# Shared scores-and-u products in batch 1, half-precision low products in batch 0's up, and alternating order of high and low products

### Which function is being tuned?

```python
def attn(x, w_attn, w_o):            # x: 8 x 512 x 256, window W = 128
    q, k, v = split(x @ w_attn.T);  q = q / W
    # each block of 128 queries sees its own block of keys and the one before it
    keep = (ti >= tjb) & (ti <= tjb + W) & (tjb != -1)
    sim = where(keep, einsum('bwie,bwje->bwij', bq, bk2), 0.0)
    return (square(relu(sim)) @ bv2) @ w_o.T

def ffn(x, w1, w2, w3):              # w1, w2: 704 x 256, w3: 256 x 704
    quantize = lambda w: clip(round(w / (mean(abs(w)) + 1e-8)), -1, 1)
    hidden = sigmoid(x @ quantize(w1).T) * (x @ quantize(w2).T)
    return hidden @ quantize(w3).T

x = x + attn(layernorm(x), w_attn, w_o)
x = x + ffn(layernorm(x), w1, w2, w3)
```

### What was edited?

- Batch 1 computes its scores and `u` as batches 2 to 7 do: for token blocks 2 and 3, one product gives the scores and `u` of the block together (`scores_and_u`), 512 and 384 columns wide; DVE and ACT treat these blocks one by one. The counts of the semaphores for `u` of blocks 2 and 3 now start at batch 1.
- Batch 0's up takes its low products in f16 too, from `w12T_16` and `x2T_lo16`. ACT writes `w12T_16` itself, right behind `w12T`, from the same PSUM bank; POOL's copies `copy_w12` and the wait for them go.
- In up and down, chunks with an odd number do the low products first and the high ones behind them. Chunk 5 of down has one part only.

```diff
--- before.py
+++ after.py
@@ -169,7 +169,7 @@
         u3_hi_ready, u23_lo_ready = sem("u3_hi_ready"), sem("u23_lo_ready")
         x_hi_ready, x_lo_ready = sem("x_hi_ready"), sem("x_lo_ready")
         x2_hi_ready, x2_lo_ready = sem("x2_hi_ready"), sem("x2_lo_ready")
-        w12_copied, w3_copied = sem("w12_copied"), sem("w3_copied")
+        w3_copied = sem("w3_copied")
         waits_alone = sem("waits_alone")
 
         block = ctx.enter_context(nc.Block())
@@ -201,7 +201,6 @@
             return [(above3[:, k, c * P:(c + 1) * P], below3[:, k, c * P:(c + 1) * P])
                     for c, k in (divmod(i, KD) for i in range(lo, hi))]
 
-        COPIES12 = [(lo, min(lo + 4, nb12)) for lo in range(0, nb12, 4)]
 
         def bank_of(b, stage, h):
 
@@ -410,7 +409,7 @@
                 x_hi, x_lo = xT_of(b)
                 bk = a_take(b, UV if j == 2 else SC, 1, need=ZT)
                 if j == 3:
-                    pe.wait_ge(u23_lo_ready, (b - 2) * 2 + 1)
+                    pe.wait_ge(u23_lo_ready, (b - 1) * 2 + 1)
                 js = slice(j * P, (j + 1) * P)
                 three(bk[:, (j - 2) * P:512], [(x_hi[:, k, js], x_lo[:, k, js], zw_hi[:, k, j * P:], zw_lo[:, k, j * P:])
                                                for k in range(KD)]).then_inc(a_full, 1)
@@ -423,9 +422,9 @@
 
                     bk = a_take(b, YA, h, need=UV)
                     pe.wait_ge(at_lo_ready, b * 2 + h + 1)
-                    if h == 1 and not (isinstance(b, int) and b < 2):
-
-                        pe.wait_ge(u23_lo_ready, (b - 1) * 2)
+                    if h == 1 and not (isinstance(b, int) and b == 0):
+
+                        pe.wait_ge(u23_lo_ready, b * 2)
                     for i in (2 * h, 2 * h + 1):
                         terms = []
                         for j in ([i - 1] if i else []) + [i]:
@@ -445,8 +444,6 @@
                         pe.wait_ge(a_drained, turn_of(b, X2T, B - 1) + 2)
                     else:
                         pe.wait_ge(x2_lo_ready, b * KD)
-                    if not (isinstance(b, int) and b == 0):
-                        pe.wait_ge(w12_copied, len(COPIES12))
                 again = not (isinstance(b, int) and b == 0 and n < 2)
                 if again:
                     if n == 1:
@@ -454,15 +451,18 @@
                     else:
                         pe.wait_ge(gate_ready, b * NU + n - 1)
                 chunks = [n, HC + n] if n < HC else [2 * HC]
-                first = isinstance(b, int) and b == 0
-                for w, part, lows in ((w12T, x2T_hi, 0), (w12T, x2T_lo, 1) if first else (w12T_16, x2T_lo16, 1)):
+                halves = [(w12T, x2T_hi), (w12T_16, x2T_lo16)]
+                if n % 2 == 1:
+
+                    halves.reverse()
+                for q, (w, part) in enumerate(halves):
                     for g, c in enumerate(chunks):
-                        if again and lows == 0 and g == 1 and n != 1:
+                        if again and q == 0 and g == 1 and n != 1:
 
                             pe.wait_ge(hid_ready, b * NU + n - 1)
                         for k in range(KD):
                             last = pe.matmul(up_bank[n % 2][g][:, :], w[:, k, c, :], part[:, k, :],
-                                             start=(lows == 0 and k == 0), stop=(lows == 1 and k == KD - 1))
+                                             start=(q == 0 and k == 0), stop=(q == 1 and k == KD - 1))
                 last.then_inc(up_full, 1)
 
             def down(b, n, tokens=range(NB)):
@@ -479,6 +479,9 @@
 
                     pe.wait_ge(hid_hi_ready, b * (NU + 1) + NU + 1)
                 parts = [(hid_hi[:, n, :], w3T), (hid_lo[:, n, :], w3T_16)] if n < HC else [(tail_st[:, :], w3T)]
+                if n % 2 == 1 and n < HC:
+
+                    parts.reverse()
                 for q, (part, w) in enumerate(parts):
                     for j in tokens:
                         if n == 0 and q == 0 and j % 2 == 0 and not (isinstance(b, int) and b == 0):
@@ -555,12 +558,14 @@
             attend(0)
             pe.wait_ge(ternary_ready, 4)
             turn_ternary((2,))
-            u_products(1)
+            u_first(1)
+            scores_and_u(1, 2)
             pe.wait_ge(tails_ready, 2)
             turn_ternary(range(3, len(FILLS12)))
             pe.wait_ge(total_ready, 3)
             turn(0, X2T, xn2, xn2_ready)
-            scores(1)
+            scores_first(1)
+            scores_and_u(1, 3)
             up(0, 0)
             up(0, 1)
             attend(1, (0,))
@@ -703,8 +708,11 @@
                     lo, hi = fill_range(n)
                     dst = w12T[:, :, :, :].rearrange("p k c q -> p (k c q)") if n < len(FILLS12) else \
                         w3T[:, :, :].rearrange("p c d -> p (c d)")
-                    act.activation(dst[:, lo * P:hi * P], FILL_BANKS[n][:, 0:(hi - lo) * P], ACT.Copy)\
-                       .then_inc(prep_drained, 1)
+                    last = act.activation(dst[:, lo * P:hi * P], FILL_BANKS[n][:, 0:(hi - lo) * P], ACT.Copy)
+                    if n < len(FILLS12):
+                        dst = w12T_16[:, :, :, :].rearrange("p k c q -> p (k c q)")
+                        last = act.activation(dst[:, lo * P:hi * P], FILL_BANKS[n][:, 0:(hi - lo) * P], ACT.Copy)
+                    last.then_inc(prep_drained, 1)
 
             def abs_sums(col, c, n, rows):
 
@@ -748,14 +756,13 @@
             z_high(1, (0,))
             squares(0, 1)
             z_high(1, (1,))
-            drain_ternary((0,))
+            drain_ternary((0, 1, 2))
             u_high(1, (0,))
-            drain_ternary((1, 2))
-            u_high(1, (1,))
-            drain_ternary((3, 4))
-            x2_high(0, (0,))
-            drain_ternary((5,))
-            x2_high(0, (1,))
+            u_high_behind_scores(1, 2)
+            drain_ternary((3,))
+            x2_high(0)
+            drain_ternary((4, 5))
+            u_high_behind_scores(1, 3)
             squares(1, 0)
             gates(0, 0)
             gates(0, 1)
@@ -929,7 +936,7 @@
                 if j == 2:
                     dve.wait_ge(a_hi, highs_of(b, UV, B - 1) + 2)
                 else:
-                    dve.wait_ge(u3_hi_ready, b - 1)
+                    dve.wait_ge(u3_hi_ready, b)
                 dve.tensor_tensor(u_lo[:, j, :], a_bank[1][:, 2 * P:], u_hi[:, j, :].bitcast(F32), ALU.subtract)\
                    .then_inc(u23_lo_ready, 1)
 
@@ -944,7 +951,7 @@
 
             def x2_low(b):
                 for k in range(KD):
-                    low(b, X2T, k, x2T_hi[:, k, :], (x2T_lo if isinstance(b, int) and b == 0 else x2T_lo16)[:, k, :])
+                    low(b, X2T, k, x2T_hi[:, k, :], x2T_lo16[:, k, :])
 
             def mask(b, h):
                 dve.wait_ge(a_full, turn_of(b, SC, B - 1) + h + 1)
@@ -1070,11 +1077,14 @@
             thresholds(2)
             norm2(0, 0, False)
             norm2(0, 1, False)
-            u_low(1)
+            u_low(1, (0,))
+            u_low_behind_scores(1, 2)
+            mask_block(1, 2)
             first_stats(2)
             x2_low(0)
             mask(1, 0)
-            mask(1, 1)
+            u_low_behind_scores(1, 3)
+            mask_block(1, 3)
             moments(2, stats1, stats1_done, mv1, mv1_ready)
             dve.wait_ge(thr_ready, 5)
             compare(above3[:, :, 0:H], w3_n[:, :, :], thr, 2, ALU.is_gt)
@@ -1234,14 +1244,6 @@
 
                 pool.tensor_copy(w3T_16[:, c0:c1, :], w3T[:, c0:c1, :].bitcast(F32)).then_inc(w3_copied, 1)
 
-            def copy_w12(ns):
-
-                pool.wait_ge(prep_drained, len(FILLS12))
-                flat, flat16 = (w[:, :, :, :].rearrange("p k c q -> p (k c q)") for w in (w12T, w12T_16))
-                for n in ns:
-                    lo, hi = COPIES12[n]
-                    pool.tensor_copy(flat16[:, lo * P:hi * P], flat[:, lo * P:hi * P].bitcast(F32)).then_inc(w12_copied, 1)
-
             pool.memset(ident[:, :], 0.0).then_inc(zeroed, 1)
             pool.memset(neg_half[:, :], -0.5).then_inc(zeroed, 1)
             pool.memset(ones[:, :], 1.0).then_inc(zeroed, 1)
@@ -1294,7 +1296,6 @@
             pool.wait_ge(prep_drained, N_FILLS)
             copy_w3(4, HC)
             inv_std2(1, (1,))
-            copy_w12(range(len(COPIES12)))
             hid_low(0, 2)
             hid_low(0, 3)
 
```

### Where does the old version spend its time?

One profiled execution on the slowest core, in us unless ns is written; L12 is line 12 of the kernel. 1 busy time (PEld: TensorE's weight loads), 2 busy tenths in 40 slices (PEclk: granted clock), 3 DMA queues, 4 the chain that ended last, 5 costly groups with the idle time before them and its releaser, 6 DMA issues.

```text
span 229.2 us, 4477 instructions
## 1 busy us (share of the span) xinstructions
PE 224.7 (98%) x1434; PEld 182.7 (80%) x1434; DVE 185.3 (81%) x395; ACT 126.3 (55%) x232; POOL 122.3 (53%) x145
## 2 busy tenths in 40 slices
PE   7999999999999999999999999999999999999995
PEld 7898898888977798758977798768977798768574
DVE  2799999789899979699879989799879936684353
ACT  1479466643755745555455745564465744464461
POOL 1720777689628741574436942574437822565350
PEclk9999999999999999999999999999999999999999
DMA  6993432000315040603023040603033040200202
GB/s 192 336 309 112 162 110 77 0 6 5 86 31 155 1 92 3 183 0 70 22 60 123 0 92 0 183 0 83 8 74 109 0 94 0 93 4 0 92 0 92
DMA packets 17661, 17.54 MB, mean 77 GB/s; under 512 B 1136, under 2 KB 17392, under 8 KB 17648
## 3 DMA queue, kind: packets, MB, share of 16 engines
q1 hardware_dynamic: 17104, 16.85, 26.1%
q10 hardware_dynamic: 544, 0.52, 0.7%
HBM read 7.41 MB, written 4.19 MB: 51 GB/s over the span
## 4 chain that ended last, share of the span: by engine, by line
PE 95%; DMA 2%; DVE 1%; SPq 0%; issue 0%
PE a_bank L348 36%; PE up L464 35%; PE d_bank L489 17%; DMA wat<-in_L_attn_w_attn_dram 2%; PE up L348 1%; PE d_bank L512 1%; PE up L512 1%; PE a_bank L339 1%; PE a_bank L489 1%; PE up L504 1%; PE up L505 1%; PE d_bank L339 0%; PE d_bank L580 0%; PE up L339 0%; DVE below L1013 0%; PE d_bank L504 0%
## 5 line engine op out<-in xcount | busy, mean ns | idle before, releaser
L1217 POOL TENSOR_TENSOR hid_lo<-hid,hid_hi 128x512 f16<-128x512 f32 x39 | 50.6, 1307 | 24.6 <-ACT hid_hi L692 24.5
L464 PE MATMUL up<-x2T_hi,w12T 128*128 128x512 f32 x176 | 53.9, 424 | 0.0
L992 DVE TENSOR_TENSOR hid<-up,gate 128x512 f32<-128x512 f32 (+1 forms) x48 | 32.9, 684 | 18.5 <-ACT gate L682 16.8
L464 PE MATMUL up<-x2T_lo,w12T 128*128 128x512 f16 (+1 forms) x176 | 46.6, 383 | 0.0
L682 ACT ACTIVATE gate<-up 128x512 f32<-128x512 f32 x40 | 23.9, 598 | 38.6 <-PE up L464 38.5
L865 DVE TENSOR_SCALAR xn<-xs,mv,rstd 128x256 f32<-128x256 f32 (+1 forms) x64 | 38.7, 687 | 1.8 <-POOL rstd L1202 1.5
L1224 POOL TENSOR_TENSOR at_lo<-sc_sq,at_hi 128x512 fp32r<-128x512 f32 (+1 forms) x16 | 18.3, 1159 | 39.9 <-ACT at_hi L674 39.9
L464 PEld LDWEIGHTS up<-x2T_hi,w12T 128*128 128x128 f32 x176 | 31.9, 189 | 7.8
L464 PEld LDWEIGHTS up<-x2T_lo,w12T 128*128 128x128 f16 (+1 forms) x176 | 15.8, 109 | 20.5 <-issue 11.2
L692 ACT ACTIVATE hid_hi<-hid 128x512 fp32r<-128x512 f32 x40 | 25.1, 627 | 6.7 <-DVE hid L992 6.4
L348 PE MATMUL a_bank<-zw_hi,xT_hi 128*128 128x256 f32 (+2 forms) x88 | 27.9, 317 | 0.0
(11 more groups left out here) (142 smaller groups left out, 451.5 us busy)
## 6 DMA issues: line engine op xcount, KB each, us to landing
xs<-in_L_attn_x_dram SPq DMA_DIRECT2D x7, 512.0 KB, 3.6
out_dram<-xs SPq DMA_DIRECT2D x7, 512.0 KB, 3.3
w_n<-turned SPq DMA_DIRECT2D x24, 128.0 KB, 2.7
wat<-turned SPq DMA_DIRECT2D x20, 128.0 KB, 2.7
w_n<-in_L_ffn_w_dram SPq DMA_DIRECT2D x2, 640.0 KB, 6.8
w_n<-in_L_ffn_w_dram SPq DMA_DIRECT2D x1, 704.0 KB, 8.4
wat<-in_L_attn_w_attn_dram SPq DMA_DIRECT2D x1, 512.0 KB, 4.7
xs<-in_L_attn_x_dram SPq DMA_DIRECT2D x1, 256.0 KB, 3.4
```

Of the source, the lines that this page charges most:

```text
L464: last = pe.matmul(up_bank[n % 2][g][:, :], w[:, k, c, :], part[:, k, :], start=(lows == 0 and k == 0), stop=(lows == 1 and k == KD - 1))
L992: dve.tensor_tensor(hid[rows, n % 2, :], up_bank[n % 2][1 if n < HC else 0][rows, :], gate[rows, n % 2, :], ALU.mult).then_inc(hid_ready, 1)
L1217: pool.tensor_tensor(o, i, h.bitcast(F32), ALU.subtract).then_inc(hid_lo_ready, 1)
```

### How long did it take before?

| | before |
|---|---|
| time, median of 3 runs | 231.92 us (231.1 to 232.25) |
| the profiled execution: time, span | 231.19 us, 229.2 us |
| PE busy | 224.7 us (98%) |
| DVE busy | 185.3 us (81%) |
| ACT busy | 126.3 us (55%) |
| POOL busy | 122.3 us (53%) |
| chain that ended last: share of PE | 95% |
| granted TensorE clock, mean | 0.999 |

### What was predicted before the run?

The prediction took TensorE, busy for 98% of the span, to bound the kernel. Savings of 0.1 + 0.4 + 0.6 = 1.1 us gave 230.8 us, range 229.7 to 232.0.

### What happened to the run time?

About level: a run takes 0.4% less time than it did.

| | before | after |
|---|---|---|
| time, median | 231.22 us (10 runs, 230.75 to 232.25) | 230.22 us (10 runs, 229.93 to 230.61) |
| ratio, 95% interval | | 0.996 (0.9947 to 0.9974) |
| the profiled execution: time, span | 231.19 us, 229.2 us | 230.28 us, 228.5 us |
| PE busy | 224.7 us | 223.2 us |
| ACT busy | 126.3 us | 129.6 us |

What follows compares the result with a forecast made beforehand.

Steps and rivals of the forecast that it cites:

- the shared products: Batch 1's scores and u: wider products save 0.48 us, about 0.4 us returns as a wait for x2T's low part; 0.1 us kept.
- batch 0's up: Batch 0's 5.5 chunks of up with f16 lows: 1.81 us a chunk against 1.86, 0.3 us less, 0.4 with the new order.
- the order: Odd chunks, all batches: about 40 fewer changes to f16 and back, 0 to 0.03 us each, 0.6 us less in all.
- What bounds the kernel: TensorE, busy for 98% of the span: only what shortens its stream counts, as long as no new wait opens.
- the slower outcome that the prediction feared: ACT's extra writes and later high parts delay batch 0's up, gates and batch 1's attention: 233.3 us; chance of slower 0.08.

### Why the total was right and the split was not

The prediction said 1.1 us less, 230.8 us from a base of 231.92; measured were 230.22 us from a base of 231.22, 1.0 us less. Its total and its range held. Of its three terms, 0.1 us for the shared products, 0.4 us for batch 0's up and 0.6 us for the order, the first two came out within about 0.1 us. The third, the largest, was three to four times too big, and almost half of the measured gain is of a kind that the sum did not have. That the two made up for each other is luck: in TensorE's stream, which is all that the sum was about, the gain is 0.54 us and not 1.1.

**The measured 1.0 us.** From the first z product to the last matmul TensorE's stream takes 213.67 us, 0.54 less than before (214.21). Of that, 0.31 us come from batch 0's low products in f16 (with that part alone in the kernel before 213.90 us) and 0.21 us from the order (with the order undone in the changed kernel 213.88 us). The shared products give nothing (with them alone 214.24 us). The other 0.4 to 0.5 us lie outside these stretches, in part before the first z product, which moves by up to 0.5 us with the landing of the inputs in any kernel, and in part outside the span: an execution of the changed kernel takes 1.72 us more than its span in the median (1.71 to 1.80), one of the kernel before 1.94 to 2.43 us, up to 3.35. With the shared products alone the time fell by 0.3 to 0.9 us though the stream did not get shorter, and time less span was 1.75 us in the median. Run again without an edit, the kernel before took the same time as before (ratio 1.0002, time less span 1.99 us in the median), so it is no accident of how the two were run. What happens outside the span is not known.

**What bounds the kernel: right.** TensorE was busy for 98% before and after. Time moved with the length of its stream and, inside it, with new waits, not with the work of the others: ACT got 3.3 us more work, POOL 3.4 us less, and with the f16 lows alone batch 0's up started 11.85 us after TensorE first turned ternary weights, against 11.87 before. So the slower outcome that the prediction feared, ACT's further writes pushing batch 0's up and what follows back by 2.5 us, did not come.

**Shared products: the mechanism right, its two sizes off.** The step was: 0.48 us of products go, and about 0.4 come back as a wait for the low part of x2T. Measured: TensorE ended the shared products 0.39 us earlier, counted from the first turn of ternary weights, and batch 0's up started only 0.07 us earlier; with the shared products alone the whole stretch from that turn to z of batch 2 was 27.20 us, as long as before (27.18). The 0.48 us came from putting 24 products of 256 columns at 2.93 us, against 2.45 us for the twelve wider ones in their place. In the timeline of TensorE before the change the first of them is recorded early:

```profile
33.59 0.36 PE L348 MATMUL a_bank<-zw_hi,xT_hi 128*128 128x256 f32 x1
33.80 0.28 PE L348 MATMUL a_bank<-zw_lo,xT_hi 128*128 128x256 f32 x1
33.91 0.28 PE L348 MATMUL a_bank<-zw_hi,xT_lo 128*128 128x256 f32 x1
```

It is 0.21 us from the second, and the other 23 take 0.118 us each, so 24 at that distance are 2.84 us. The further 0.09 us of the first stay after the change, and 2.84 - 2.45 is the measured 0.39. The 0.4 us of wait was also more than the prediction's own times gave, 0.19 us from TensorE's arrival at 36.04 us to the end of DVE's work at 36.23, with no figure for the rest. Measured, TensorE was done at what would be 36.13 us in the trace before, 0.10 us ahead of that end; DVE's result came 0.06 us later than before, counted from the same turn, TensorE started 0.15 us behind it, and that makes 0.31 us. The rest went behind the wait, where the first four matmuls took 1.01 us and not 0.93.

With DVE making that low part earlier, batch 0's up started 0.31 us earlier, and from there to z of batch 2 the kernel took 0.48 us longer: TensorE now waited 0.31 us for POOL's `at_lo`, which hangs on DVE's mask of batch 1's scores. That mask came 0.36 us later, partly because in this order DVE stood idle for 0.25 us waiting for ACT. So the wait moved to a later result of DVE, and the stream got 0.20 us longer instead of shorter. Whether another order of DVE's work would keep the gain is open.

**f16 lows in batch 0: right.** The step was 0.3 us, 0.4 with the new order. Measured: 0.31 us, and 0.05 for the order. It agrees with an estimate from the distances from start to start: 22 products of 512 columns, each 0.2325 us in fp32r and 0.216 us in f16, make 0.36 us, less what the five further changes between fp32r and f16 in batch 0's up cost. TensorE did not feel ACT's further writes; before the change ACT had 4.5 us of idle time ahead of batch 1's u.

**The order: the term that failed.** The step was: about 40 changes to f16 and back to fp32r less, 0 to 0.03 us each, 0.6 us in all. The count is right: TensorE's trace has 97 stretches of f16 matmuls with the order undone and 59 with it. The price was not: measured were 0.15 us with the order alone in the kernel before and 0.21 us between the changed kernel and the same with the order undone, so 0.004 to 0.006 us each. With high and low matmuls of up taken in turn one by one, 152 such changes more than in the changed kernel, it was 0.012 us each, 1.88 us in all; why more than for groups is not shown. The step took the middle of its estimate, 0 to 0.03 us, and multiplied it by 40, so that the error of a hundredth became the largest term. It was right in that the length of an fp32r group behind f16 (1.26 to 1.28 us against 1.10) is not its cost: the first fp32r matmul of such a group is recorded early, 0.04 us behind the start of the last f16 one.

In the trace an fp32r weight load takes 189 ns and an f16 one 98 ns. The Trainium skill, page "TensorE: Matmul & The Clock Gate", section "Weight-path perf modes — Fast Weight Load (FWL) and DoubleRow", says that faster loads are on for full 128-column weights that are not fp32, about twice as fast; the trace agrees. Whether the 0.01 us of a change come from the longer load is not shown; most of the load is hidden behind the f16 matmul in any case. The same page, section "Back-to-back issue gap", gives N / 2.4 + 2.5 ns as the gap of an isolated matmul, 216 ns for 512 columns, and about 131 ns for a sustained stream with its weight loads. The stream here has a weight load for every matmul, and its f16 matmuls are 0.216 us apart and its fp32r ones 0.2325 us: the first figure agrees with the f16 groups, the second does not, and the measurement decides.

**What stays open.** Why time less span differs is not settled. The five kernels whose trace has 1422 matmul records of TensorE (all have the shared products) stay between 1.68 and 1.80 us in all 47 executions; those with 1434 go above that in part of theirs: the kernel before, the f16 lows alone, the shared products with six idle matmuls added (8 of 12), and, least, the order alone (4 of 12). Adding the matmuls brought the spread back, so it goes with what TensorE executes, but not with the number of matmuls alone: the order alone left that number unchanged and still lowered the median to 1.73 us. The profile shows nothing ahead of the span or behind it.

### What carries over to other kernels?

In a kernel in which one engine is busy for 98%, cut its stream at fixed marks and compare stretch by stretch: here that told 0.03 us apart, where ten timed executions of each kernel left an interval of 0.6 us. Products removed ahead of a point where another engine's queue delivers are worth only what that queue lets through; look at what the queue delivers next as well, for here the wait moved there. When a count of matmuls is priced from a trace, leave out the first one of a run, which can be recorded early: that was 0.09 us of a forecast 0.48. A type change between matmuls should be priced from start-to-start times over whole cycles, or by a kernel that has many more of them, not from the length of single records.

### What did the runs show of the hardware that was not expected?

- Going to f16 and back to fp32r for every pair of matmuls of 512 columns costs 0.012 us a pair, though each fp32r record behind f16 is 0.58 us long and not 0.40.
- Two kernels with the same span can differ by 0.2 to 0.7 us in time: with only the shared products the time was 0.6 us lower by its ratio at a median span of 228.8 us in both. Six matmuls that do nothing useful, about 1.3 us in the span, brought the spread outside the span back (1.71 to 2.79 us).
- Six fp32 matmuls of two columns, with weights loaded for each, took 1.25 us, 0.1 us for each of their 12 records.
